# Attention's end by orders alone: halves of one product, reciprocals in PSUM, earlier projections and powers

### What does this kernel compute?

```python
attn = softmax(einsum('bqd,bkd->bqk', Q, K) * scale)
context = einsum('bqk,bkd->bqd', attn, V).reshape(B, L, D)
out = context @ Wo.T + bo
out = out + x                       # x: the normalised input of attention
mu, var = mean(out), mean(square(out - mu))
out = (out - mu) / sqrt(var + eps) * gamma + beta
h = h + out
x3 = layernorm(h)                   # input of router, experts and shared convolutions
```

### What does the change do?

TensorE takes the first eight transposes of head 2's sum ahead of head 1's transpose back, out of a product that VectorE now gives in two halves. The residual and bias products of the two sums `o` and `h` are parted and moved to other places in TensorE's order, and the second output projection stands inside the last group of context sums. The reciprocals of heads 2 and 3 are written to a PSUM bank and not to SBUF. VectorE centres the rows of group 1 ahead of the statistics of group 2. GpSimd takes its powers (`inv_std`) ahead of subtractions (`outer_low`), two of which now stand behind the last power. ScalarE copies the first context rows ahead of a weight and zeroes some tiles at other places.

```diff
                 l_ap, r_ap, h_ap = (t.rearrange("p g n -> p (g n)")[:, part] for t in (wu03_l[:, k], raw02[:, k], wu_h[:, 3 * k]))
                 pool.tensor_tensor(l_ap, r_ap, h_ap, ALU.subtract).then_inc(S("wu_l_pool"), 1)
 
+            inv_std(1, 0)
             pool.wait_ge(S("wu_h_done"), 2)
             outer_low(0, 0)
             outer_low(0, 1)
-            inv_std(1, 0)
+            inv_std(1, 1)
             outer_low(0, 2)
+            inv_std(1, 2)
             outer_low(1, 0)
-            inv_std(1, 1)
-            outer_low(1, 1)
-            inv_std(1, 2)
-            outer_low(1, 2)
             for k in range(len(GROUPS)):
                 inv_std(2, k)
+            for g in (1, 2):
+                outer_low(1, g)
             pool.wait_ge(S("wu_h_done"), 3)
             pool.tensor_tensor(wu12_l[:, 0], wu12[:, 0], wu_h[:, 1], ALU.subtract).then_inc(S("wu1_l"), 1)
             pool.wait_ge(S("wu_h_done"), 4)
...
 
                 mm(ps[bank][:, 0:len(tiles) * D], ident_s[:], src[:, tiles[0]:tiles[-1] + 1, :], start=True, stop=False)
 
-            def residual_and_bias(k):
-
-                residual(O_BANKS[k], x1, LN_GROUPS[k])
-                bias_row(3, ps[O_BANKS[k]][:, 0:len(LN_GROUPS[k]) * D], LN_GROUPS[k], False)
-
             def attention_out(k):
 
                 pe.wait_ge(S("cT_done"), k + 1)
                 for i in LN_GROUPS[k]:
                     ins = mm(o_ps[i], cT[:, i * P:(i + 1) * P], wqkvo_s[:, 3, :], start=False, stop=(i == LN_GROUPS[k][-1]))
                 ins.then_inc(S("o_mm"), 1)
+
+            def open_sums(kind, k):
+
+                residual({"o": O_BANKS, "h": H2_BANKS}[kind][k], {"o": x1, "h": h}[kind], LN_GROUPS[k])
+
+            def bias_in(kind, k):
+
+                bank, n = {"o": O_BANKS, "h": H2_BANKS}[kind][k], len(LN_GROUPS[k])
+                bias_row({"o": 3, "h": 4}[kind], ps[bank][:, 0:n * D], LN_GROUPS[k], False)
 
             pe.wait_ge(S("k_done"), 2)
             values(1)
             pe.wait_ge(S("v_done"), 2)
             pe.wait_ge(S("prod1"), 1)
             score_columns(1, (0, DH), True)
+            pe.wait_ge(S("prod2"), 1)
+            score_columns(2, (0, 4), False)
             pe.wait_ge(S("q_done"), 1)
             scores_back(1)
-            pe.wait_ge(S("prod2"), 1)
-            score_columns(2, (0, DH), True)
+            score_columns(2, (4, DH // 2), False)
+            pe.wait_ge(S("prod2"), 2)
+            score_columns(2, QK_HALVES[1], True)
+            pe.wait_ge(S("k_done"), 3)
+            open_sums("o", 1)
             pe.wait_ge(S("sub_done"), 2)
             pe.wait_ge(S("pv0_0"), 1)
             contexts((0,), (0, T // 2), False)
...
             score_columns(3, QK_HALVES[1], True)
             contexts((0,), (T // 2, T), False)
             scores_back(3)
-            pe.wait_ge(S("sub_done"), 3)
-            residual_and_bias(0)
-            pe.wait_ge(S("k_done"), 3)
-            residual_and_bias(1)
-            for part in range(2):
-                pe.wait_ge(S(f"pv1_{part}"), 1)
-                contexts((1, 2), PV_PARTS[1][part], part == 1)
+            pe.wait_ge(S("es_done"), 3)
+            open_sums("o", 0)
+            bias_in("o", 1)
+            pe.wait_ge(S("pv1_0"), 1)
+            contexts((1, 2), PV_PARTS[1][0], False)
+            pe.wait_ge(S("pv1_1"), 1)
+            contexts((1, 2), PV_PARTS[1][1], True)
+            bias_in("o", 0)
             pe.wait_ge(S("pv2_0"), 1)
             contexts((3, 4), PV_PARTS[2][0], False)
             attention_out(0)
             pe.wait_ge(S("pv2_1"), 1)
             contexts((3, 4), PV_PARTS[2][1], True)
-            for part in (0, 1):
-                pe.wait_ge(S(f"pv3_{part}"), 1)
-                contexts((5, 6), PV_PARTS[3][part], False)
+            pe.wait_ge(S("pv3_0"), 1)
+            contexts((5, 6), PV_PARTS[3][0], False)
+            attention_out(1)
+            open_sums("o", 2)
+            pe.wait_ge(S("pv3_1"), 1)
+            contexts((5, 6), PV_PARTS[3][1], False)
             pe.wait_ge(S("pv3_2"), 1)
             contexts((5, 6), PV_PARTS[3][2], True)
-            attention_out(1)
-            residual_and_bias(2)
+            bias_in("o", 2)
+            open_sums("h", 0)
+            bias_in("h", 0)
             attention_out(2)
-            for bank, tiles in zip(H2_BANKS, LN_GROUPS):
-                residual(bank, h, tiles)
-                bias_row(4, ps[bank][:, 0:len(tiles) * D], tiles, False)
+            for k, tiles in enumerate(LN_GROUPS):
+                if k:
+                    open_sums("h", k)
+                    bias_in("h", k)
                 for i in tiles:
                     pe.wait_ge(S("scaled_mean"), i + 1)
                     pe.wait_ge(S("diag_done"), i + 1)
...
             A(wu_h[:, 0], raw02[:, 0], ACT.Copy).then_inc(S("wu_h_done"), 1)
             exps(3)
             A(wu_h[:, 3], raw02[:, 1], ACT.Copy).then_inc(S("wu_h_done"), 1)
+            context_rows(0)
             act.wait_ge(S("ld_rc"), 32)
             A(wrc1_h[:], wrc1_s[:], ACT.Copy).then_inc(S("rch_done"), 1)
-            context_rows(0)
             context_rows(1)
 
             def diagonals(k):
...
             diagonals(0)
             context_rows(2)
             diagonals(1)
-            act.wait_ge(S("wu_sum"), 32)
-            A(wu_h[:, 1], wu12[:, 0], ACT.Copy).then_inc(S("wu_h_done"), 1)
-            diagonals(2)
             act.wait_ge(S("pool_cst"), 4)
             A(rT9[:, 0, 0, :], zero_s[:, 0:B], ACT.Copy).then_inc(S("zeroed"), 1)
             A(rT9[:, NT + 1, 1, :], zero_s[:, 0:B], ACT.Copy).then_inc(S("zeroed"), 1)
             A(both[:, NT, :], zero_s[:, 0:E], ACT.Copy).then_inc(S("zeroed"), 1)
-            act.wait_ge(S("wu_l_pool"), 3)
-            for a in (0, T + 2):
-                A(xp[:, a:a + 2], zero_s[:].rearrange("p (t b) -> p t b", b=B), ACT.Copy).then_inc(S("xp_zero"), 1)
+            act.wait_ge(S("wu_sum"), 32)
+            A(wu_h[:, 1], wu12[:, 0], ACT.Copy).then_inc(S("wu_h_done"), 1)
+            diagonals(2)
             A(wu_h[:, 2], wu12[:, 1], ACT.Copy, scale=-1.0).then_inc(S("wu_h_done"), 1)
             act.wait_ge(S("nmr_done"), 1)
             for i in LN_GROUPS[0]:
...
                 act.wait_ge(S("x3T_mm"), k + 1)
                 A(by_tile(xh[:])[:, tile_range(2, k)], tile_columns(k), ACT.Copy).then_inc(S("xh_done"), 1)
 
+            act.wait_ge(S("wu_l_pool"), 3)
+            for a in (0, T + 2):
+                A(xp[:, a:a + 2], zero_s[:].rearrange("p (t b) -> p t b", b=B), ACT.Copy).then_inc(S("xp_zero"), 1)
             for k in range(len(LN_GROUPS)):
                 act.wait_ge(S("xl_done"), k + 1)
                 A(xp[:, 2:T + 2].rearrange("p (h i) b -> p i h b", h=2)[:, tile_range(2, k)], tile_columns(k), ACT.Copy)\
...
 
                 dve.wait_ge(S("exp_done"), h + 1)
                 link(V.tensor_reduce(sden[:, h, :], weight(h), AX.X, ALU.add))
-                link(V.reciprocal(sden[:, h, :], sden[:, h, :]))
-                V.tensor_tensor(weight(h), weight(h), sden[:, h, :].rearrange("p (r o) -> p r o", o=1).broadcast_to([P, T, T]),
+                inverse = ps[S_BANK[h]][:, SS + 4:SS + 4 + T] if h >= 2 else sden[:, h, :]
+                link(V.reciprocal(inverse, sden[:, h, :]))
+                V.tensor_tensor(weight(h), weight(h), inverse.rearrange("p (r o) -> p r o", o=1).broadcast_to([P, T, T]),
                                 ALU.mult).then_inc(S("es_done"), 1)
 
             def score_inner(h):
...
             normalise_weights(0)
             dve.wait_ge(S("q_mm"), 3)
             dve.wait_ge(S("k_done"), 3)
-            product_qk(V, 2).then_inc(S("prod2"), 1)
+            for half in QK_HALVES:
+                product_qk(V, 2, *half).then_inc(S("prod2"), 1)
             dve.wait_ge(S("s_mm1"), 1)
             softmax_in(1)
             dve.wait_ge(S("q_mm"), 4)
...
             for k in (1, 2):
                 dve.wait_ge(S("o_mm"), k + 1)
                 ln_stats(1, o_ps, k)
-            for k in (1, 2):
                 scaled_less_mean(k)
             for k, tiles in enumerate(LN_GROUPS):
                 dve.wait_ge(S("h2_mm"), tiles[-1] + 1)
```

### Where does the old version spend its time?

One profiled execution on the slowest core, in us unless ns is written; L12 is line 12 of the kernel. 1 busy time (PEld: TensorE's weight loads), 2 busy tenths in 40 slices (PEclk: granted clock), 3 DMA queues, 4 the chain that ended last, 5 costly groups with the idle time before them and its releaser, 6 DMA issues.

```text
span 155.2 us, 3246 instructions
## 1 busy us (share of the span) xinstructions
PE 145.1 (94%) x1091; PEld 132.1 (85%) x1091; DVE 121.4 (78%) x356; ACT 77.3 (50%) x206; POOL 85.6 (55%) x84
## 2 busy tenths in 40 slices
PE   7998898999999879999999999999999999999950
PEld 2797697999999638989999979999999999979830
DVE  0088989988965789999486567999999999895771
ACT  2224960215504989980412326677777777741030
POOL 3073799799999984006777600254544455560230
PEclk9999999999999999999999999999999999999995
DMA  4999999995970004502992149999899994104303
GB/s 158 286 396 412 295 214 270 209 124 102 184 127 2 0 0 101 106 0 33 340 347 90 54 120 320 405 361 346 293 326 309 319 314 162 38 34 136 121 0 118
DMA packets 19764, 29.37 MB, mean 189 GB/s; under 512 B 4854, under 2 KB 14198, under 8 KB 19748
## 3 DMA queue, kind: packets, MB, share of 16 engines
q1 hardware_dynamic: 16984, 21.69, 44.6%
q0 software_dynamic: 1840, 6.31, 17.5%
q10 hardware_dynamic: 924, 1.17, 2.5%
HBM read 19.94 MB, written 5.28 MB: 163 GB/s over the span
## 4 chain that ended last, share of the span: by engine, by line
PE 69%; DVE 13%; ACT 7%; POOL 7%; issue 2%; DVEq 0%; POOLq 0%
PE psum L760 17%; PE psum L788 13%; PE psum L802 12%; PE psum L910 4%; PE psum L578 4%; POOL wu_l L495 3%; PE psum L544 3%; PE psum L649 2%; DVE prod L355 2%; PE psum L775 2%; DVE es L1275 2%; DVE pv L364 1%; POOL rstd L444 1%; PE psum L843 1%; ACT x L977 1%
## 5 line engine op out<-in xcount | busy, mean ns | idle before, releaser
L529 POOL DMA_INDIRECT ys_rows<-yb,xid x22 | 21.1, 961 | 25.2 <-ACT yb L1175 25.2
L1165 ACT ACTIVATE wu<-psum,wring 128x128 f32<-128x128 f32 x92 | 26.0, 371 | 11.3 <-PE psum L788 11.3
L1462 DVE SCALAR_TENSOR_TENSOR tb<-psum,wring,wu 128x128 f32<-128x128 f32 x92 | 25.9, 344 | 0.8
L802 PE MATMUL psum<-wring,tb 128*128 128x128 f32 x184 | 24.6, 276 | 0.2 <-DVE tb L1462 0.2
L788 PE MATMUL psum<-xTb,wring 128*128 128x128 f32 x184 | 24.3, 275 | 0.1
L802 PEld LDWEIGHTS psum<-wring,tb 128*128 128x128 f32 x184 | 22.4, 192 | 1.1 <-DVE tb L1462 1.0
L788 PEld LDWEIGHTS psum<-xTb,wring 128*128 128x128 f32 x184 | 22.4, 192 | 0.3 <-issue 0.3
L519 POOL DMA_INDIRECT xs_rows<-xT_s,slot x14 | 13.8, 989 | 14.6 <-DVE slot L1395 10.6
L364 POOL TENSOR_TENSOR pv<-es,vt 128x896 f32<-128x896 f32 (+3 forms) x5 | 16.5, 3410 | 1.2 <-DVE es L1275 1.2
L760 PE MATMUL psum<-dsf_h,wu_h 128*128 128x384 f32 (+1 forms) x48 | 11.6, 352 | 0.0
L666 PE MATMUL psum<-ident_s,pv 128*128 128x128 f32 x98 | 11.3, 272 | 0.0
(11 more groups left out here) (186 smaller groups left out, 285.5 us busy)
## 6 DMA issues: line engine op xcount, KB each, us to landing
wring<-wexp SPq DMA_DIRECT2D x23, 514.0 KB, 4.8
wu<-raw POOLq DMA_DIRECT2D x2, 1536.0 KB, 11.7
raw<-wsh SPq DMA_DIRECT2D x2, 768.0 KB, 9.2
xs_rows<-zero_s SPq DMA_DIRECT2D x1, 1472.0 KB, 15.9
ys_rows<-zero_s SPq DMA_DIRECT2D x1, 896.0 KB, 17.6
xT_s<-xT SPq DMA_DIRECT2D x2, 384.0 KB, 5.5
wu<-wsh SPq DMA_DIRECT2D x1, 768.0 KB, 7.7
wu<-wu_h POOLq DMA_DIRECT2D x1, 768.0 KB, 5.7
```

The source lines that it names most:

```text
L529: pool.indirect_dma_start(ys_dram, bass.IndirectOffsetOnAxis(ap=xid[:, j:j + 1], axis=0), yb[:, j % NY, :], None)\
L802: ins = mm(y_ps(j), tb[:, j % NTT, c, :], wring[:, j % NR, W2 + c * P:W2 + (c + 1) * P], start=(c == 0), stop=(c == HC - 1))
L1165: ins = A(eb[:, j % NEB, c, :], ps[U_BANKS[j % NU]][:, c * P:(c + 1) * P], ACT.Exp, bias=wring[:, j % NR, B1 + c:B1 + c + 1])
L1462: ins = V.scalar_tensor_tensor(tb[:, j % NTT, c, :], ps[U_BANKS[j % NU]][:, c * P:(c + 1) * P], wring[:, j % NR, B1 + c:B1 + c + 1], eb[:, ...
```

### What were the times without the change?

| | before |
|---|---|
| median of 3 runs | 157.82 us (157.49 to 158.56) |
| the profiled execution | 157.07 us |
| its span in the trace | 155.2 us |
| TensorE matmul busy | 145.1 us (94%) |
| VectorE busy | 121.4 us (78%) |
| ScalarE busy | 77.3 us (50%) |
| GpSimd busy | 85.6 us (55%) |
| attention and its end in the trace | about 23 to 58 us |

### What happened to the run time?

Run time went up by 0.79%.

The change makes the kernel slower, by less than 1%. Its median is 158.69 us (157.81 to 161.07, 7 runs), that of the kernel before, run beside it, 157.70 us (157.30 to 158.56, 7 runs); the ratio is 1.0079, with a 95% interval of 1.0043 to 1.0116. The profiled execution of the changed kernel took 161.07 us, span 159.1 us. It is the slowest of the seven and as a slow run left out of the ratio, and the size of each loss is therefore read from the experiments' profiles as well.

The account below looks back on a forecast made before the run. The prediction took TensorE to bound the kernel, so the change was worth the earlier start of the first convolution, 0.9 to 1.1 us: 157.8 - 1.0 = 156.8 us, with 8 in 10 between 155.8 and 158.1.

Parts of the forecast that it names:

- TensorE bounds the kernel: Whole kernel: TensorE busy nearly without a break, waits almost wholly on it from the first convolution at 58.03 us.
- TensorE's gap of 0.56 us ahead of head 1's transpose back: Ahead of the context sums: TensorE's 0.56 us wait for head 1's scores is filled with eight transposes of head 2.
- GpSimd's powers come sooner: On GpSimd: powers go ahead of subtractions; the first no longer ends at 46.70 us behind two of them.
- `x3` and the convolution start 0.9 to 1.1 us sooner: At the first convolution: `x3`, its transposes and the convolution start 0.9 to 1.1 us sooner.
- the sums of group 1: TensorE's context sums of group 1: begin 0.9 us ahead of 37.48 us.
- ScalarE's copy of `wu_h`: On ScalarE at 53.22 us: this copy, which holds `x3`, starts some 1.2 us sooner.
- the second norm's first power: On GpSimd: no longer held by the 1.26 us of the subtraction at 51.71 us.
- the bias product: On TensorE: 0.64 us, about half of it in a full queue, moves behind the next sums.
- the reciprocal in PSUM: Off TensorE's path: may shorten the multiplication of 1.06 us, twice; adds nothing to the gain.
- all behind them follows: From the convolution to the end: everything moves sooner with the start of `x3` and the convolution, 1.0 us in the sum.
- a rival by which these two subtractions push the low weights 2 us later: Behind GpSimd's last power: VectorE's sums and router gates wait for late weights and DMA; 159.2 us, no separate chance given.

### Why was the prediction wrong?

The forecast was 156.8 us; the time is 158.69 us, against 157.70 us before. The main cause is a collision that the new order makes: GpSimd's 3.5 us subtraction for the low weights of the shared convolution now starts at 58.23 us, just ahead of VectorE's sum of two SBUF tensors at 58.83 us, and that sum took 3.92 us instead of 1.48. With GpSimd's order alone put back, the changed kernel took 157.45 us against 157.94 for the kernel before beside it. With that order alone put into the kernel before, it took 159.59 us. With fills that read nothing in place of the subtraction, as long and as late, the changed kernel took 157.11 us against 157.94, and its sums 1.2 us each.

The prediction held that TensorE bounds the kernel, so that the change is worth what it moves the first convolution. This is right for what lies behind the experts' count, which took 87.5 us in every profile, and wrong for the 10 us before it. There VectorE's list (three sums, two low parts, the router) was full as well: from 58.59 to the router's logits at 64.80 us with one gap of 0.23 us. A hold of 2.4 us on it goes straight to the router, and from there to TensorE.

It held that TensorE's gap of 0.56 us ahead of head 1's transpose back is filled, that GpSimd's powers come sooner, and that `x3` and the convolution start 0.9 to 1.1 us sooner. The start is right in size where GpSimd doesn't wait for its DMA. In the changed kernel with only ScalarE's zeroing of `xp` put back there was no such wait, and the convolution began 33.02 us behind GpSimd's first product of weights and values, against 34.19 before: 1.17 us sooner. Counted the same way, the sums of group 1 began 0.94 us sooner there (forecast 0.9) and ScalarE's copy of `wu_h` 1.4 us (forecast 1.2). In one profile each, the changed kernel with GpSimd's order put back kept 0.56 us of it, and GpSimd's new order alone in the kernel before gave 0.12 us, so the two parts are worth more together than their sum. The profiled execution of the changed kernel shows none of the gain, for GpSimd waited 1.50 us for the DMA that adds weights, and TensorE 0.96 us for GpSimd's next product at 39.80. The profiles don't tie that wait to the change: the kernel before with only the subtraction held back had it too (1.41 us), and there the distance was 35.63 us, so like against like the changed kernel's is 1.45 us shorter (35.63 - 34.18).

Two details were off. The prediction took the second norm's first power to be free of the 1.26 us subtraction ahead of it. One of the reordered subtractions still stands there: with the zeroing put back it ran from 51.02 to 52.29 us, and the power began at 52.25, 0.3 us after its input was ready at 51.94, where it was 0.8 us before (52.94 against 52.12). And the bias product was put at about half of its 0.64 us, while from its start to the next product's it was 0.48 us (36.46 to 36.94).

That the reciprocal in PSUM may shorten the multiplication off TensorE's path: right, 1.06 to 0.36 us, twice. The prediction put no reason beside it. The rows give one, and it is the one that the prediction missed elsewhere. With both inputs in SBUF the multiplication ended 0.2 us behind the end of GpSimd's product each time (35.34 against 35.13, 40.56 against 40.34); with one in PSUM it ran in the middle of it.

The step that failed is the one by which, once `x3` and the convolution start sooner, "all behind them follows". The prediction took the start of the convolution for the end of the matter, put what follows at nothing, and never laid GpSimd's new list against VectorE's. In its place the stretch from the convolution to the count of the experts' tokens became 2.4 us longer (12.09 us at full clock against 9.70). The row of the large subtraction before the change (55.60 to 59.06) with that of the first sum (58.59, 1.48 us) held the warning: 0.47 us of overlap, and a sum 0.3 us longer than its 1.15. Two subtractions of 1.25 us moved in front of it could only push it over the sums. The prediction did name a rival by which these two subtractions push the low weights 2 us later, for 159.2 us. It came near the measured 158.69 us, and the large subtraction did start 2.6 us later (58.23 against 55.60), but the rival's mechanism was VectorE and the router waiting for late weights, and the fills, which come as late, took 157.11 us: the nearness is luck. The prediction gave slower by over 1% a chance of 0.07 and within 1% one of 0.66; the measured 0.8% lies within 1%, on the slow side and above the stated range of 155.8 to 158.1 us.

The sum with the measured terms, both from the profile with the zeroing put back: 1.2 us won ahead of the convolution, 2.4 us lost behind it at full clock, is 1.2 us slower; the medians differ by 0.99 us (158.69 - 157.70). In the profiled execution of the changed kernel the lower clock adds to it: its stretch from convolution to count is 13.67 us against 12.09 us, 1.6 us more. How the loss is shared out in the executions of the changed kernel that were not profiled is not shown.

The Trainium skill, page "SBUF — State Buffer", section "SBUF: two separate sides", calls the ports that the two engines share an exclusive lock, held for a whole instruction, when VectorE has two SBUF inputs and GpSimd's instruction reads SBUF. The traces agree: the sum ends 1.0 us behind the subtraction's end, the thirds of the cut subtraction and the sums lengthen each other to 2.2 and 2.3 us, the fill, which only writes, leaves the sums at 1.15 to 1.22 us, and a multiplication of VectorE with one input in PSUM took 0.36 us in the middle of a 4.23 us product of GpSimd.

### What carries over to other kernels?

Before an instruction is moved later in one engine's list, lay it against what the other engine of the pair VectorE and GpSimd does at its new place: two SBUF inputs on one side and a read of SBUF on the other cost nearly the sum of both durations here, and cutting the long one into three only dealt it out. Two remedies worked: another place for the long instruction, and another memory (PSUM) for one input. An instruction that doesn't read SBUF, as the fills, left the sums alone too, where the work allows one. An engine that is busy 78% of the time, as VectorE here, can be the bound for 10 us of a kernel that TensorE bounds in the main; ask of each stretch how much room its list has before a delay reaches the end.

### What did the runs show of the hardware?

- A held instruction of VectorE counts as busy: the first sum reads 3.92, 3.98, 4.20 and 4.38 us in four kernels and 1.15 us beside the fills, while the waits of VectorE's rows show nothing of it (a wait of 0.2 us at most). The length of a row against its twin is what shows it.
- TensorE's granted clock fell to the lower level behind the wait in some executions and not in others. The changed kernel's profile has 1.15 us of wait at 62.78 and then a granted clock of 0.57 on average from 64 to 72 us; the profile with the zeroing put back has as long a wait (1.15 us) and full clock throughout. In the 2 us around the wait TensorE was busy 0.85 us in the one (62 to 64) and 0.93 us in the other (61 to 63). The kernel before with GpSimd's new order had a shorter wait (0.93 us) and more busy time around it (1.14 us, 62 to 64), and yet its granted clock was 0.79 on average from 64 to 72 us. So neither the wait nor the busy time around it tells the cases apart. The windows of the changed kernel, each row giving the stretch, its length, the busy time of the five engines, then the granted clock, the DMA share and GB/s:

```profile
62.00:64.00 2.00, 0.85 (x17) 0.77 (x15) 2.00 (x3) 1.22 (x2) 0.60 (x1) 1.00 0.48 98
64.00:72.00 8.00, 8.00 (x45) 7.16 (x46) 6.43 (x30) 7.24 (x12) 0.00 (x0) 0.57 0.36 74
```

- The DMA of 1536 KB that GpSimd issues near 22 us made it wait 1.02 to 1.50 us in four of the eight profiles and not at all in the other four, with either order of TensorE.
